# Rotary embedding: a rotation matmul against a DMA exchange of neighbouring partitions

### What is the reference?

```python
q, k, v = x @ Wq.T, x @ Wk.T, x @ Wv.T           # then split in heads
def _rope(t):
    x1, x2 = t[..., ::2], t[..., 1::2]
    rot = jnp.stack([-x2, x1], axis=-1).reshape(t.shape)
    return t * cos + rot * sin
q, k = _rope(q), _rope(k)
scores = einsum('bhqd,bhkd->bhqk', q, k) * SCALE + causal_mask
```

### What was edited?

The rotation matmul, ACT's copy to qk0 and POOL's cosine multiply go. DVE now reads each projection from PSUM twice, with one instruction that multiplies by the scale and the signed sine into `sined`, and one that multiplies by the scale and the cosine into qT or kT. SP then issues two DMAs per tile, which copy the even partitions of `sined` to the odd ones of `swapped` and the reverse (64 rows of 2 KB each), and DVE adds `swapped` one rotation later. A projection bank is free when DVE has read it, where it was free after ACT's copy. The first scores wait for the rotary sums of their own features only. The sine table gets its signs once, at the start. The names of semaphores and buffers that only go or come are cut.

```diff
@@ -174,12 +175,12 @@
         prob = vp[:, TT * D:2 * TT * D].rearrange("p (b h k) -> p b h k", b=2, h=2)
         sims = vp[:, :].rearrange("p (t j m k) -> p t j m k", t=TT, j=2, m=4)
         pT = sb("pT", [P, 2, 2, 512])
-        qk0 = pT[:, 0]
+        sined = pT[:, 0]
         k2T = sb("k2T", [P, CC, LKV])
         v2 = sb("v2", [P, D])
         rinvs = sb("rinvs", [P, D])
         attnT = sb("attnT", [P, CC, P])
-        rot = [rinvs[:, :], attnT[:, :, :].rearrange("p c k -> p (c k)")]
+        swapped = [rinvs[:, :], attnT[:, :, :].rearrange("p c k -> p (c k)")]
         x2 = sb("x2", [P, TT, D])
         y3 = sb("y3", [P, TT, D])
         gate = [qT[:, 0], qT[:, 1]]
...
@@ -309,9 +309,13 @@
                     if earlier(b) or k > W_Q:
                         load(k)
 
-                for h in range(4):
-                    sp.wait_ge(proj_done, at(b, 12, 2 * h + 2))
-                    load(W_O + h)
+                for i in range(ROTATIONS):
+                    if i % 2 == 1:
+                        sp.wait_ge(proj_done, at(b, 12, i + 1))
+                        load(W_O + i // 2)
+                    sp.wait_ge(sined_ready, at(b, ROTATIONS, i + 1))
+                    for odd in range(2):
+                        sp.dma_start(swapped[i % 2][1 - odd:P:2, :], sined[odd:P:2, i % 2, :]).then_inc(swap_in[i % 2], 16)
                 sp.wait_ge(proj_done, at(b, 12, 12))
                 load(W_Q2)
                 load(W_Q2 + 1)
...
@@ -386,27 +390,16 @@
                     if earlier(b):
                         pe.wait_ge(hid_ready, at(b, CHUNKS, -1))
                 else:
-                    pe.wait_ge(qk0_ready, at(b, 8, i - 1))
+                    pe.wait_ge(sined_ready, at(b, ROTATIONS, i - 1))
                 by_feature(b, T[:, i % 2], W_Q if i < 4 else W_K, i % 4, xT).then_inc(proj_done, 1)
 
-            def rotate_qk(b, i):
-                pe.wait_ge(qk0_ready, at(b, 8, i + 1))
-                if i == 0 and not earlier(b):
-                    pe.wait_ge(const_ready, 1)
-                if i < 2:
-                    if earlier(b):
-                        pe.wait_ge(hid_ready, at(b, CHUNKS, 0))
-                else:
-                    pe.wait_ge(rot_used, at(b, 8, i - 1))
-                mm(rot_banks[i % 2], lhsT=rotate[:, :], rhs=qk0[:, i % 2, :], start=True, stop=True).then_inc(rot_done, 1)
-
             def project_v(b, t, h):
 
 
                 if t < 2 and h == 0:
-                    pe.wait_ge(qk0_ready, at(b, 8, 7 + t))
-                if t == 2 and h == 0:
-                    pe.wait_ge(rot_used, at(b, 8, 8))
+                    pe.wait_ge(sined_ready, at(b, ROTATIONS, 7 + t))
+                if t == 0 and h == 0 and earlier(b):
+                    pe.wait_ge(hid_ready, at(b, CHUNKS, 0))
                 if t == 3 and h == 0:
                     pe.wait_ge(v_ready, at(b, TT, t))
                 last = by_token_half(b, v_bank(t), W_V, xT[:, :, t * P:(t + 1) * P], h)
...
@@ -416,9 +409,12 @@
             def self_scores(b, u):
                 t, p = divmod(u, PAIRS)
                 width = (t + 1) * P
+                if t == 0 and p % 2 == 0:
+                    pe.wait_ge(rope_ready, at(b, ROTATIONS, CC + p // 2 + 1))
                 if u == 0:
-                    pe.wait_ge(rope_ready, at(b, 8, 8))
-                    if earlier(b):
+                    if not earlier(b):
+                        pe.wait_ge(const_ready, 1)
+                    else:
                         pe.wait_ge(acc_taken, at(b, TT, 0))
                 if u >= 2:
                     pe.wait_ge(p_ready, at(b, UNITS, u - 1))
...
@@ -620,13 +616,9 @@
                     project_qk(b, i)
                     if i == 1 and earlier(b):
                         down(b - 1, CHUNKS - 1)
-                    if i >= 1:
-                        rotate_qk(b, i - 1)
-                for h in range(2):
-                    project_v(b, 0, h)
-                rotate_qk(b, 7)
-                for h in range(2):
-                    project_v(b, 1, h)
+                for t in range(2):
+                    for h in range(2):
+                        project_v(b, t, h)
                 for u in range(SELF_END):
                     tile, stage = divmod(u - PAIRS, PAIRS)
                     if u < SELF_UNITS:
...
@@ -773,14 +765,9 @@
                 copy(actT[:, :, t * P:(t + 1) * P], src.rearrange("p (c k) -> p c k", c=CC)).then_inc(xt_ready, 1)
 
             def batch(b, first):
-                for i in range(8):
-                    act.wait_ge(proj_done, at(b, 12, i + 1))
-                    if i >= 2:
-                        act.wait_ge(rot_done, at(b, 8, i - 1))
-                        act.wait_ge(cosq_ready, at(b, 8, i - 1))
-                    copy(qk0[:, i % 2, :], T[:, i % 2], scale=SELF_SCALE if i < 4 else 1.0).then_inc(qk0_ready, 1)
-                    if not first and i >= 1:
-                        expert_silus(b - 1, deferred_steps(i - 1))
+                if not first:
+                    for place in range(ROTATIONS - 1):
+                        expert_silus(b - 1, deferred_steps(place))
                 take_v(b, 0)
                 if not first:
                     for place in (BESIDE_V - 2, BESIDE_V - 1, BESIDE_V):
...
@@ -883,13 +870,20 @@
             v = nc.vector
             bc = lambda ap, axis, shape: ap.unsqueeze(axis).to_broadcast(shape)
 
-            def rope(b, i):
-                dve.wait_ge(rot_done, at(b, 8, i + 1))
-                v.tensor_tensor(rot[i % 2], rot_banks[i % 2], sin[:, :], ALU.mult).then_inc(rot_used, 1)
+            def rope_parts(b, i):
+
+                dve.wait_ge(proj_done, at(b, 12, i + 1))
+                scale = SELF_SCALE if i < 4 else 1.0
+                v.scalar_tensor_tensor(out=sined[:, i % 2, :], in0=T[:, i % 2], scalar=scale, in1=sin[:, :],
+                                       op0=ALU.mult, op1=ALU.mult)
+                v.scalar_tensor_tensor(out=(qT if i < 4 else kT)[:, i % 4, :], in0=T[:, i % 2], scalar=scale,
+                                       in1=cos[:, :], op0=ALU.mult, op1=ALU.mult).then_inc(sined_ready, 1)
+
+            def rope_sum(b, i):
                 dst = (qT if i < 4 else kT)[:, i % 4, :]
-                dve.wait_ge(cosq_ready, at(b, 8, i + 1))
-                dve.wait_ge(rot_used, at(b, 8, i + 1))
-                v.tensor_tensor(dst, dst, rot[i % 2], ALU.add).then_inc(rope_ready, 1)
+                dve.wait_ge(sined_ready, at(b, ROTATIONS, i + 1))
+                dve.wait_ge(swap_in[i % 2], at(b, 32 * ROTATIONS // 2, 32 * (i // 2 + 1)))
+                v.tensor_tensor(dst, dst, swapped[i % 2], ALU.add).then_inc(rope_ready, 1)
 
             def self_max(b, u):
                 width = (u // PAIRS + 1) * P
...
@@ -1107,11 +1101,14 @@
                     deferred(b, START)
                     add_mlp(b - 1)
                 for i in range(ROTATIONS):
-                    rope(b, i)
+                    rope_parts(b, i)
                     if not first:
                         deferred(b, FIRST_ROTATION + i)
+                    if i >= 1:
+                        rope_sum(b, i - 1)
                 if not first:
                     deferred(b, BESIDE_V)
+                rope_sum(b, ROTATIONS - 1)
                 for u in range(SELF_END):
                     tile, stage = divmod(u - PAIRS, PAIRS)
                     if stage == 4 and tile >= 0:
...
@@ -1175,6 +1172,8 @@
             link(v.tensor_copy(maskh[:, :], vp[:, 0:128]))
             link(v.tensor_scalar(identb[:, :], identf[:, :], HUGE, None, ALU.mult))
             link(v.tensor_copy(maskb[:, :], vp[:, 128:128 + LKV]))
+            link(v.tensor_reduce(out=sign[:, :], in_=rotate[:, :], axis=AX.X, op=ALU.add))
+            link(v.tensor_scalar(sin[:, :], sin[:, :], sign[:, 0:1], None, ALU.mult))
             v.tensor_scalar(bq_scaled[:, :], bcols[:, 0, :], CROSS_SCALE, None, ALU.mult).then_inc(const_ready, 1)
             clear_links()
             batch(0, True)
...
@@ -1221,18 +1220,8 @@
                 pool.wait_ge(x_in, at(b, 16, 16))
                 for t in range(TT):
                     g.tensor_tensor(xres[:, t, :], xres[:, t, :], bo_all[:, :], ALU.add).then_inc(xb_ready, 1)
-                for i in range(ROTATIONS):
-                    pool.wait_ge(qk0_ready, at(b, 8, i + 1))
-                    if earlier(b) and i == 1:
-                        pool.wait_ge(hid_ready, at(b, CHUNKS, 0))
-                    if earlier(b) and i == 3:
-                        pool.wait_ge(down_done, at(b, CHUNKS, 0))
-                    g.tensor_tensor((qT if i < 4 else kT)[:, i % 4, :], qk0[:, i % 2, :], cos[:, :],
-                                    ALU.mult).then_inc(cosq_ready, 1)
-                    if not first:
-                        deferred(b, i)
                 if not first:
-                    for place in range(BESIDE_V - 1, FIRST_CROSS):
+                    for place in range(FIRST_CROSS):
```

(12 more changed lines are left out.)

### What does the profiler show before the change?

The page is one execution under the profiler, slowest core; times in us unless marked ns, Lnnn a source line. Parts: engine busy times, 40 slices in busy tenths (PEclk is TensorE's granted clock), DMA queues, the critical chain, the costliest instruction groups (busy, mean ns, idle before and its releaser), DMA issues.

```text
span 3558.2 us, 53657 instructions
## 1 busy us (share of the span) xinstructions
PE 3347.2 (94%) x16896; PEld 2053.1 (58%) x16896; DVE 2786.2 (78%) x7335; ACT 1076.4 (30%) x3401; POOL 1332.3 (37%) x1189
## 2 busy tenths in 40 slices
PE   8999999999899999999999998999989999899995
PEld 5774467744676446764477544775457744577432
DVE  2339888798877988779886897869888698886975
ACT  3541045311552015420164102641025410344111
POOL 3004642146322563126521265213643046430564
PEclk9999999999999999999999999989999999999998
DMA  3115632256223553236522374214743157331654
GB/s 124 36 38 182 229 122 96 70 195 223 92 94 103 195 197 90 82 113 213 191 86 74 128 259 153 76 70 157 261 136 98 43 182 250 115 118 41 197 169 122
DMA packets 204337, 482.35 MB, mean 136 GB/s; under 512 B 87953, under 2 KB 89361, under 8 KB 201969
## 3 DMA queue, kind: packets, MB, share of 16 engines
q0 software_dynamic: 150016, 281.21, 25.6%
q1 hardware_dynamic: 54000, 197.29, 15.5%
HBM read 734.14 MB, written 8.39 MB: 209 GB/s over the span
## 4 chain that ended last, share of the span: by engine, by line
PE 70%; DVE 17%; issue 6%; ACT 4%; POOL 2%; DMA 1%; SPq 0%; DVEq 0%; POOLq 0%; ACTq 0%
PE T L603 12%; PE S L614 11%; PE M L373 8%; PE M L603 6%; PE O L603 6%; DVE y L1064 5%; DVE rowsG L1017 4%; PE O L460 4%; PE T L445 4%; PE O L572 3%; PE S L542 2%; PE S L429 2%; PE T L558 2%; PE T L512 2%; PE S L431 1%
## 5 line engine op out<-in xcount | busy, mean ns | idle before, releaser
L1207 POOL DMA_INDIRECT rowsG<-table_dram,idx x1024 | 1131.5, 1105 | 1422.9 <-DVE y L1064 966.5
L1017 DVE CUSTOM_DVE_ANT_0 rowsG<-rowsG,x 128x512 f32<-128x512 f32 x1024 | 742.9, 767 | 82.5 <-DMA rowsG<-table_dram,idx 51.9
L1064 DVE SCALAR_TENSOR_TENSOR y<-rowsG,gvalid,y 128x512 f32<-128x512 f32 x944 | 718.6, 761 | 24.1
L714 ACT ACTIVATE pT<-T 128x512 f32<-128x512 f32 (+4 forms) x704 | 307.6, 486 | 587.0 <-PE T L445 246.7
L614 PE MATMUL S<-ring,qT 128*128 128x512 f32 x1024 | 461.8, 594 | 11.2 <-DVE qT L1103 11.0
L603 PE MATMUL T<-actT,ring 128*128 128x512 f32 x1024 | 450.7, 593 | 0.0
L614 PEld LDWEIGHTS S<-ring,qT 128*128 128x128 f32 x1024 | 193.4, 190 | 261.4 <-issue 236.3
L603 PEld LDWEIGHTS T<-actT,ring 128*128 128x128 f32 x1024 | 194.3, 190 | 241.7 <-issue 240.7
L897 DVE TENSOR_REDUCE nmax<-S 128x2 f32<-128x256 f32 (+3 forms) x256 | 209.8, 822 | 109.6 <-PE S L433 104.6
L745 ACT ACTIVATE vp<-S,nmax 128x512 f32<-128x512 f32 (+3 forms) x512 | 265.8, 530 | 96.9 <-DVE nmax L897 95.1
L1214 POOL DMA_DIRECT2D out_dram<-y x32 | 18.9, 594 | 651.9 <-DVE y L943 649.3
(11 more groups left out here) (156 smaller groups left out, 4783.8 us busy)
## 6 DMA issues: line engine op xcount, KB each, us to landing
ring<-pieces_dram SPq DMA_DIRECT2D x336, 512.0 KB, 4.7
rowsG<-table_dram,idx POOLq DMA_INDIRECT x1024, 4.7
xT<-x_feat_dram SPq DMA_DIRECT2D x8, 1024.0 KB, 8.6
xres<-x_tok_dram SPq DMA_DIRECT2D x8, 1024.0 KB, 11.6
out_dram<-y POOLq DMA_DIRECT2D x32, 256.0 KB, 3.4
ctxT<-ctx_feat_dram SPq DMA_DIRECT2D x8, 240.0 KB, 12.2
bo_all<-rows_dram SPq DMA_DIRECT2D x2, 256.0 KB, 5.7
cos<-consts_dram SPq DMA_DIRECT2D x1, 256.0 KB, 5.2
```

The lines of the kernel that those rows point to most:

```text
L714: return nc.scalar.activation(dst, src, ACT.Identity, bias=bias, scale=scale)
L1017: return v.tensor_tensor_reduce(out=rowsG[:, g % SLOTS, 0:D], in0=rowsG[:, g % SLOTS, 0:D], in1=x2[:, t, :], scale=1.0, scalar=0.0, op0=AL ...
L1064: ins = v.scalar_tensor_tensor(out=y3[:, t, :], in0=rowsG[:, g % SLOTS, D:EROW], scalar=gvalid[:, t, e:e + 1], in1=base, op0=ALU.mult, op1 ...
L1207: g.indirect_dma_start(out=rowsG[:, n % SLOTS, :], out_offset=None, in_=table, in_offset=bass.IndirectOffsetOnAxis(ap=idx[:, t, e:e + 1], ...
```

### How long did it take before?

| what | value |
|---|---|
| time, median of 3 runs | 3560.83 us (3555.15 to 3565.94) |
| span of the profiled execution | 3558.2 us |
| PE busy | 3347.2 us (94%) |
| DVE busy | 2786.2 us (78%) |
| ACT busy | 1076.4 us (30%) |
| POOL busy | 1332.3 us (37%) |
| share of the chain that ended last | PE 70%, DVE 17%, issue 6%, ACT 4%, POOL 2%, DMA 1% |
| PE waits for DVE at the first scores (L431) | 48.1 us in 7 waits |
| DVE waits for POOL before the rotary sum (L892) | 22.2 us in 15 waits |
| ACT waits for POOL before the copy to qk0 (L714) | 104.9 us in 20 waits |
| PE idle before the rotation matmul, for ACT and DVE (L401) | 22.1 us in 20 waits |
| DMA engines' mean share, last batch's rotation stage | 0.38 |

### What happened to the run time?

The kernel now needs 1.4% less time.

The changed kernel takes 3507.5 us (median of 4 runs, 3503.4 to 3514.1), the kernel before in the same series 3559.6 us: ratio 0.9855, 95% interval 0.984 to 0.987. The profiled execution has a span of 3501.7 us (before 3558.2).

A forecast was written before the change was run, and what follows sets the result against it. The prediction took DVE to pace the rotation stage of batches two to eight. It summed 5 us (first batch) and 14 us (slow matmuls), less about 4 for exchange waits, to 15 us: 3546 us, range 3512 to 3592.

The forecast's parts named there:

- PE's rotation matmuls: Rotation stage: removing 0.86 us per rotation, 6.9 us a batch, from PE only becomes more waiting in the seven later batches.
- the first batch: Rotation stage without expert work on DVE: most of the removed PE time counts, about 5 us gained.
- the slow matmuls behind PE's pause: At the first scores and a few units later: slow matmuls may go, 2 us a batch, 14 in all.
- within about 2 us of where they did: Later batches: the first scores start within about 2 us of their old place, so no gain there.
- DVE's stalls beside POOL: Rotation stage: DVE loses its stalls beside and behind POOL's cosine multiply, about 7 us in the last batch.
- DVE's additional instructions: Rotation stage: one more DVE instruction per rotation, about 0.76 us each, costs 6.1 us a batch.
- spread over small ones: Before the first scores: PE's 7 us pause is divided into small pauses.
- the two right terms: The first batch's gain of about 5 us and the 14 us from slow matmuls that may go.
- waits at the exchange: DMA exchange before each rotary sum: mostly hidden, with about 4 us lost to waits at the last exchange.
- The other side: Exchanges queue, DVE waits about 1 us per sum, PE slows: 6 us a batch lost, about 3600 us; slower by over 0.3%: 0.24.

### Why was the prediction right about the pace and wrong about the size?

**The main cause.** DVE paces the rotation stage of seven of the eight batches, and it was slowed by POOL. While POOL multiplied projections by the cosine, or added to the residual at the start of the stage, DVE's instructions with two operands in SBUF took longer than their 0.7 us: 1.7 to 3.0 us beside multiplies, up to 7.1 us beside the row of adds with the first multiply behind it. Summed over the seven batches, such stretching was 73.2 us before the change and 16.3 us after, where only the adds are left. With only POOL's multiplies put back as dead work, the changed kernel took 3546.5 us in place of 3507.5 (some 36 us more by the two ratios to the kernel before). With only the cosine multiply moved from POOL to DVE, the old kernel took 3528.6 us against 3563.4, although the pacing engine had one more instruction per tile.

**Right: PE's rotation matmuls were off the path in the later batches.** The forecast gave their removal nothing there. 55 us of PE work went and 52 us were gained, but that is coincidence. Left out of the old kernel alone, the matmuls brought 7 us (3556.8 us); put back into the changed kernel, they cost 15 us (3522.8 us; 18 us by the two ratios), of which the trace has 5.8 in the first batch and 1.5 in each later one, where one of the eight (0.86 us) now stands between the two value projections, on the way to the scores.

**Right: the first batch, forecast to gain about 5 us.** It has no expert work on DVE; its rotation stage shortened by 6.0 us.

**Right: the slow matmuls behind PE's pause, 14 us forecast.** PE used to stand still for 7 us before the first scores and then ran at a granted clock of 0.52 for the next 7.4 us. With the pause gone from there it was 1.00, and the self-attention of all batches shortened by 15.7 us, all of it in the seven later ones; the first, which had no such pause, took the same. With POOL's multiplies back that part stayed (993.6 us, against 995.9 in the changed kernel and 1011.6 before), so it is separate from the main cause. The pause was not only spread over small ones, as forecast: 4.1 to 4.7 us of it moved to the third projection of each later batch. The matmuls behind it were slow too (a granted clock of 0.61 over 3.6 us in the last batch), but there DVE paces. Which part of the change moved the pause was not tried.

**Wrong: the step that left the first scores of the later batches "within about 2 us of where they did".** It set DVE's stalls beside POOL, about 7 us in the last batch, against 6.1 us for DVE's additional instructions, and gave the balance nothing. By the two traces the scores start 3.3 us earlier in each later batch, 23.2 us in seven: 16.3 ahead of DVE's first rotary instruction and 6.9 behind it. Both terms erred in the same direction: the first left out what stood ahead of its count, the second was priced too high.

- The stalls were counted from DVE's first sine multiply on, and there 7 us was right (4.9 us of stretching in each later batch, and 2.3 us of waits for POOL in the last; over the whole kernel these waits are 21.3 us by the trace, where the table of before has 22.2). Somewhat more stretching stood ahead of it, 38.9 us in seven batches against 34.3 behind: the expert dots that open the stage ran beside POOL's residual adds and its first cosine multiplies. In two batches several dots took 1.75 us each instead of 0.69, in the other five one dot took 4.0 to 7.1 us. In the changed kernel the adds run for more than half of their time while DVE is idle at the turn of the batch, as the last batch shows, and no multiply follows. So the first rotary instruction comes 2.3 us earlier after the first projection in each later batch (16.3 us in seven; with POOL's multiplies back as dead work 11.3 of these were lost again). The forecast held that point fixed.
- The extra DVE instruction was priced at 0.76 us, the mean of one that reads two SBUF operands and a scalar. The new ones took 0.68 us and started 0.61 us apart: 8 of them cost about 5 us in a batch, not 6.1. The scores start 1.0 us earlier after the first rotary instruction (36.6 us for 37.6), although six more DVE instructions and a value projection of 3.7 us now stand ahead of them. "Within about 2 us" held for this distance.

The spans differ by 56.5 us where 15 were forecast. Of the 41.5 us between, 23.2 are this step, 11.6 the stretch behind the self-attention and 4 the exchange (both below); the rest is 2.7 us by which the two right terms were low.

**Wrong, small: 4 us taken off for waits at the exchange.** In the later batches it hides almost wholly. Its transfers landed in a median of 2.6 us in one of the two buffers and 3.5 in the other, less than the 5.2 us of the load it was priced by, and DVE waited for them 14.8 us in all, in 11 waits. 9.6 us of that stand in the first batch, where PE also waited for weights and which still gained 6.0 us; at the end of the last batch's stage the wait was 0.71 us, with the score matmuls running beside it.

**Not forecast: 11.6 us behind the self-attention.** As much (11.8 us) lies between the first cross score and the first matmul of the expert queries. In one batch this stretch took 65.4 us at a granted clock of 0.84 before and 61.9 us at 0.89 after, with the same matmuls. The three profiled kernels without PE's pause before the first scores have less time behind the first cross score (2104.7 to 2110.3 us) than the three with it (2117.6 to 2125.3). But it is not so in every batch: from before to after, four batches took about 3 us less, two the same within 0.4 us, and two 0.6 to 0.7 us more. The runs of the changed kernel also spread over 11 us, and its profiled execution was the fastest of them. So part of the 11.6 us may be that spread, and whether anything ties the clock there to the pause stays open.

**The other side did not come.** The forecast's way to a slower kernel, near 3600 us, was that DVE would wait at each sum and that PE, tied to DVE at every projection, would run slowly. PE does wait (61 us in 36 waits at the projections) and runs slowly behind the longest of these waits, but the projection of a tile had time to spare: its next reader was DVE, busy with expert steps. DVE waited for a projection only 4.0 us in all, in four waits of the first batch.

### What carries over to other kernels?

Before pricing a move of work between engines, look at what each engine's instructions cost while the engine it leaves is running: compare the same instruction's time inside and outside the other's busy spans, from the start of the stage and not from the first line that the diff touches. Work taken from POOL and given to DVE can make DVE faster. And an agreement between the busy time removed and the time gained proves nothing: putting the removed work back as dead work, one engine at a time, took two runs and showed that it was the wrong engine.

### What did the runs show of the hardware?

- In the rotation stage DVE and POOL (GpSimd) held each other up only where DVE had both operands in SBUF. In the changed kernel with POOL's multiplies back, DVE's sums of two SBUF tiles took 1.49 and 1.97 us beside a multiply; its two instructions that read the projection from PSUM and a table from SBUF took 0.68 us while POOL multiplied. The Trainium skill, page "SBUF — State Buffer", section "Who interferes with whom", states that a DVE instruction with two SBUF inputs contends with a GpSimd instruction that reads SBUF, and that one with at most one SBUF input, outside the two-port performance modes, does not; these rows agree. That the place of an instruction's operands goes with whether POOL can hold it up was not foreseen.
- How they held each other up differed. In the last batch they alternated: beside POOL's adds each dot took 1.75 us, somewhat less than its own 0.69 and one add (1.23), and the four adds took 6.49 us, where they took 4.93 us in the changed kernel, when DVE stood still for more than half of them. In batch five the four adds, begun 1.67 us before the dot, took 4.94 us as if alone, and the dot took 5.04 us, until the adds and the first multiply were over. What decides between the two was not tried.
- A DMA exchange of neighbouring partitions within SBUF, 64 rows of 2 KB, took 1.9 us at the least, 3.1 in the median and 5.9 at the most from issue to landing, beside gathers and weight loads.
